# State-space loop: weighted states kept in PSUM, diagonals by ScalarE, and eight of 64 units weighted by GpSimd

### Which function is being tuned?

```python
def _L1_attn_a_ref(hidden_states, W_in, conv_w, conv_b, W_x, W_dt, b_dt, A_log, D, W_out):
    D_IN = 1024
    N = 16
...
    dt = jax.nn.softplus(ts @ W_dt.T + b_dt)
    A = -jnp.exp(A_log.astype(jnp.float32))

    def step(state, inp):
        dt_t, B_t, C_t, u_t = inp
        dA = jnp.exp(dt_t[..., None] * A)
        state = state * dA + (dt_t * u_t)[..., None] * B_t[:, None, :]
        y = jnp.einsum('bdn,bn->bd', state, C_t)
        return (state, y)
...
    y = ys.transpose(1, 0, 2) + x * D
    y = y * jax.nn.silu(gate)
    return y @ W_out.T
```

### Which lines change?

The result of the scan of an odd unit that VectorE weights goes into PSUM, over the unit's decays, and the product with C goes back to the slot. ScalarE may write the next decays into that buffer only after the product, and has to clear its first column again. Units with `u % 8 == 3` (8 of 64) keep their state in the slot and are multiplied by C on GpSimd. The first drive waits for all 8 tiles of the input products. The first half's diagonals are made by ScalarE (16 activations of 128 x 128), after the gates; those of the second half stay on GpSimd.

```diff
--- before.py
+++ after.py
@@ -204,6 +204,10 @@
 
         return self.slots[u % 5].rearrange("p (j n) -> p j n", j=2)
 
+    def state(self, u):
+
+        return self.unit(u) if on_tensor(u) or on_gpsimd(u) else self.decay(u)
+
     def diagonals(self, k):
 
         return self.crep[:, 2 * k:2 * k + 2, :].rearrange("p x (t n) -> p x t n", t=NT)
@@ -215,7 +219,7 @@
 
 
 def on_gpsimd(u):
-    return False
+    return u % 8 == 3
 
 
 def held_upto(u):
@@ -1392,6 +1396,13 @@
                    ACT.Copy).then_inc(s.c_copied, 1)
     for j in range(2, NM):
         gate(j)
+    act.wait_ge(s.c_copied, 1)
+    for k in (0, 2):
+        for x in range(2):
+            for t in range(NT):
+                one = act.activation(m.diagonals(k)[:, x, t, :], m.ident[:, :], ACT.Identity,
+                                     scale=m.cT[:, t, 2 * k + x:2 * k + x + 1])
+        one.then_inc(s.diagonals, 1)
 
     def keep(j):
 
@@ -1415,7 +1426,11 @@
             if q < NM and k == 0:
                 act.wait_ge(s.dt_made, j + 1)
             if u >= 2:
-                act.wait_ge(s.scanned, u - 1)
+                if on_tensor(u - 2) or on_gpsimd(u - 2):
+                    act.wait_ge(s.scanned, u - 1)
+                else:
+                    act.wait_ge(s.weighted, swept_upto(u - 2))
+                    act.activation(m.decay(u)[:, :, 0:1], m.minus_half[:, 0:2].unsqueeze(2), ACT.Relu)
             for x in range(2):
                 n = 8 * half + 2 * k + x
                 one = act.activation(m.decay(u)[:, x, 1:S], m.dt[:, j, 1:S], ACT.Exp,
@@ -1437,13 +1452,10 @@
         pool.tensor_tensor(m.unit(u), m.unit(u), m.crep[:, 2 * k:2 * k + 2, :],
                            ALU.mult).then_inc(s.held_weighted, 1)
 
-    def diagonal(half, k):
-        n = 8 * half + 2 * k
-        if half:
-            pool.wait_ge(s.state_added, 4 * (NM - 1) + k + 2)
-        elif k == 0:
-            pool.wait_ge(s.inner_made, 2 * NM)
-            pool.wait_ge(s.c_copied, 1)
+    def diagonal(k):
+
+        n = 8 + 2 * k
+        pool.wait_ge(s.state_added, 4 * (NM - 1) + k + 2)
         for x in range(2):
             one = pool.tensor_tensor(m.diagonals(k)[:, x], m.ident[:, :].unsqueeze(1).to_broadcast([P, NT, P]),
                                      m.cT[:, :, n + x:n + x + 1].to_broadcast([P, NT, P]), ALU.mult)
@@ -1453,21 +1465,15 @@
     for u in range(units):
         q, k = divmod(u, 4)
         half, j = divmod(q, NM)
-        if half == 0 and k == 0:
-            pool.wait_ge(s.du_made, j + 1)
+        if u == 0:
+            pool.wait_ge(s.du_made, NM)
         pool.wait_ge(s.rep_b[k], 16 * (half + 1))
-        if u < 5:
-            pool.wait_ge(s.dt_made, (2, 4, 4, 4, 6)[u])
-        elif on_tensor(u - 5):
-            pool.wait_ge(s.state_turned, u - 5 + 2)
-        else:
-            pool.wait_ge(s.summed, summed_upto(u - 5))
+        if u >= 5:
+            pool.wait_ge(*((s.state_turned, u - 5 + 2) if on_tensor(u - 5) else (s.summed, summed_upto(u - 5))))
         pool.tensor_tensor(m.unit(u), m.xs[:, j, :].unsqueeze(1).to_broadcast([P, 2, S]),
                            m.brep[:, 2 * k:2 * k + 2, :], ALU.mult).then_inc(s.driven, 1)
-        if u in (2, 3):
-            diagonal(0, 2 * (u - 2))
         if u in (4 * NM + 2, 4 * NM + 4):
-            diagonal(1, u - 4 * NM - 2)
+            diagonal(u - 4 * NM - 2)
         if u >= 2 and on_gpsimd(u - 2):
             weight(u - 2)
 
@@ -1521,14 +1527,14 @@
             u = 4 * q + k
             dve.wait_ge(s.decays, u + 1)
             dve.wait_ge(s.driven, u + 1)
-            dve.tensor_tensor_scan(m.unit(u).rearrange("p j n -> p (j n)"),
+            dve.tensor_tensor_scan(m.state(u).rearrange("p j n -> p (j n)"),
                                    m.decay(u).rearrange("p j n -> p (j n)"),
                                    m.unit(u).rearrange("p j n -> p (j n)"), 0.0, ALU.mult,
                                    ALU.add).then_inc(s.scanned, 1)
             if not on_tensor(u) and not on_gpsimd(u):
                 dve.wait_ge(s.scanned, u + 1)
                 dve.wait_ge(s.rep_c[k], 16 * (half + 1))
-                dve.tensor_tensor(m.unit(u), m.unit(u), m.crep[:, 2 * k:2 * k + 2, :],
+                dve.tensor_tensor(m.unit(u), m.state(u), m.crep[:, 2 * k:2 * k + 2, :],
                                   ALU.mult).then_inc(s.weighted, 1)
             if k == 0 and q > NM:
                 read_out(q - 1 - NM)
```

### Where does the old version spend its time?

The page is one execution under the profiler, slowest core; times in us unless marked ns, Lnnn a source line. Parts: engine busy times, 40 slices in busy tenths (PEclk is TensorE's granted clock), DMA queues, the critical chain, the costliest instruction groups (busy, mean ns, idle before and its releaser), DMA issues.

```text
span 3850.0 us, 45817 instructions
## 1 busy us (share of the span) xinstructions
PE 3336.6 (87%) x17108; PEld 1672.3 (43%) x17152; DVE 2474.4 (64%) x3153; ACT 1614.7 (42%) x2827; POOL 1067.8 (28%) x752
## 2 busy tenths in 40 slices
PE   0997898899988988999789889998898897998999
PEld 0442334554523345545234455452244554544544
DVE  7646449976465499754554897555548984563654
ACT  0343536523435365234363653243626532443523
POOL 5010007840100078401000685001015941101010
PEclk6898999998989989989999899898998998989999
DMA  4210000022200000122000001320001013022020
GB/s 133 78 71 10 1 1 33 34 73 84 71 10 1 1 33 33 69 88 71 10 1 1 34 33 61 96 71 10 1 1 34 34 38 85 13 67 76 7 62 12
DMA packets 138681, 158.13 MB, mean 41 GB/s; under 512 B 49885, under 2 KB 99801, under 8 KB 138329
## 3 DMA queue, kind: packets, MB, share of 16 engines
q1 hardware_dynamic: 138457, 155.09, 12.6%
HBM read 101.43 MB, written 11.27 MB: 29 GB/s over the span
## 4 chain that ended last, share of the span: by engine, by line
PE 57%; DVE 20%; issue 11%; ACT 6%; DMA 3%; SPq 2%; POOL 0%; DVEq 0%; ACTq 0%; another core or an unknown queue 0%; POOLq 0%
DVE arena L1524 8%; PE banks L648 7%; PE banks L631 6%; PE banks L599 6%; PE banks L1111 4%; PE banks L1247 4%; DVE row_max L704 3%; PE banks L952 3%; PE banks L806 3%; DMA arena<-in_wo 3%; PE banks L419 2%; DVE xn L1524 2%; ACT arena L767 2%; PE banks L1101 2%; PE banks L1160 2%
## 5 line engine op out<-in xcount | busy, mean ns | idle before, releaser
L767 ACT ACTIVATE arena<-banks 128x512 f32<-128x512 f32 (+1 forms) x1216 | 652.4, 576 | 571.9 <-PE banks L634 355.9
L704 DVE TENSOR_REDUCE row_max<-banks 128x1 f32<-128x384 f32 (+4 forms) x960 | 739.6, 793 | 236.8 <-PE banks L602 150.2
L1465 POOL TENSOR_TENSOR arena<-arena 128x1024 f32<-128x1024 f32 x204 | 546.1, 2692 | 385.9 <-DMA arena<-state_rows 233.7
L398 POOL TENSOR_SCALAR ln_rstd<-ln_mean_var 128x1 f32<-128x1 f32 x112 | 42.2, 377 | 2128.7 <-DVE ln_mean_var L354 2128.7
L599 PE MATMUL banks<-arena 96*128 96x128 bf16 (+2 forms) x1504 | 471.5, 363 | 99.3 <-DVE arena L1008 39.8
L631 PE MATMUL banks<-arena 128*128 128x512 bf16 (+4 forms) x1524 | 449.6, 335 | 39.1 <-ACT arena L767 21.3
L1524 DVE TENSOR_TENSOR_SCAN arena<-banks,arena 128x1024 f32<-128x1024 f32 x204 | 458.8, 2270 | 5.5 <-ACT banks L1421 5.5
L1421 ACT ACTIVATE banks<-arena,A 128x511 f32<-128x511 f32 x512 | 332.4, 685 | 301.8 <-DVE arena L1524 228.1
L648 PE MATMUL banks<-arena 128*32 128x512 f32 (+3 forms) x3072 | 326.4, 498 | 0.9
L599 PEld LDWEIGHTS banks<-arena 96*128 96x128 bf16 (+1 forms) x1536 | 146.2, 103 | 394.8 <-DVE row_max L704 219.2
L1313 PE MATMUL banks<-arena 128*128 128x128 f32 x2048 | 258.1, 279 | 51.4 <-ACT arena L1407 51.4
(11 more groups left out here) (198 smaller groups left out, 4903.5 us busy)
## 6 DMA issues: line engine op xcount, KB each, us to landing
arena<-arena SPq DMA_DIRECT2D x312, 128.0 KB
arena<-state_rows SPq DMA_DIRECT2D x48, 512.0 KB, 3.5
arena<-in_W_inT SPq DMA_DIRECT2D x8, 2048.0 KB, 11.4
arena<-in_W_outT SPq DMA_DIRECT2D x4, 2048.0 KB, 11.1
arena<-in_x SPq DMA_DIRECT2D x4, 1024.0 KB, 5.8
arena<-in_wq SPq DMA_DIRECT2D x4, 1024.0 KB, 5.4
arena<-in_wk SPq DMA_DIRECT2D x4, 1024.0 KB, 7.9
arena<-in_wv SPq DMA_DIRECT2D x4, 1024.0 KB, 10.1
```

What stands on the lines that cost most here:

```text
L704: dve.tensor_reduce(m.mx[:, hg % 2, v:v + a.pair * tile.heads], scores, AX.X, ALU.max).then_inc(a.maxed, 1)
L767: act.activation(a.probs[:, i % SLOTS, tile.all()], m.bank[:, a.second_bank(i), tile.all()], ACT.Exp, scale=a.scale).then_inc(a.exped, 1)
L1465: pool.tensor_tensor(m.unit(u), m.xs[:, j, :].unsqueeze(1).to_broadcast([P, 2, S]), m.brep[:, 2 * k:2 * k + 2, :], ALU.mult).then_inc(s.dr ...
```

### What were the times without the change?

| | before |
|---|---|
| median of 3 runs | 3852.25 us (3843.1 to 3852.87) |
| the profiled execution's own time | 3851.74 us |
| its span | 3850.0 us |
| mean granted TensorE clock, share of full speed | 0.94 |
| PE busy | 3336.6 us (87%) |
| DVE (VectorE) busy | 2474.4 us (64%) |
| ACT (ScalarE) busy | 1614.7 us (42%) |
| POOL (GpSimd) busy | 1067.8 us (28%) |
| scans, L1524, 256 in all | mean 2270 ns |
| odd units times C on DVE, L1531, the 104 of them that lie in the arena | 199.0 us, mean 1913 ns |
| drives on POOL, L1465, the 204 of them that lie in the arena | 546.1 us, mean 2692 ns |

### What was predicted before the run?

VectorE was taken to bound the loop, with TensorE close behind; 9 us in the second half, 3 in the first and 1 ahead of the loop make 13 us a pass, 52 over four passes: 3800 us, range 3772 to 3830.

### Did it help?

New time over old: 0.9844, so faster.

| | before | after |
|---|---|---|
| median (runs) | 3852.18 us (3843.1 to 3852.87, 4 runs) | 3790.84 us (3787.46 to 3791.66, 4 runs) |
| ratio, 95% interval | | 0.9844 [0.9827, 0.9862] |
| span of the profiled execution | 3850.0 us | 3785.7 us |
| mean granted TensorE clock | 0.94 | 0.938 |

The kernel became 61 us (1.6%) faster; 3800 us, 3772 to 3830, had been forecast. Four lines of the page after: engine busy times, the chain that ended last by engine, and the rows of GpSimd's drives and VectorE's scans in SBUF (busy us, mean ns | idle before, releaser).

What follows compares the result with a forecast made beforehand.

Steps and rivals of the forecast that it cites:

- VectorE bounds the loop, and TensorE soon would: In the loop: about 30 us of VectorE's 205 a pass go; gain 9 us in the second half, 3 in the first.
- the product from PSUM takes a steady 1.25 to 1.35 us: VectorE's product with C, 1.91 us in the mean, loses about 0.6 us at each of 24 products a pass.
- eight products a pass taken from VectorE help, 1.91 us each: In the loop: the 8 products a pass that go to GpSimd relieve VectorE of the whole 1.91 us each.
- its other side: GpSimd becomes the limit, holding up TensorE's sum and next drives 2.5 us at 32 units: some 3890 us; slower, chance 0.05.
- the later first drive and ScalarE's diagonals gain 1 us a pass: Ahead of the loop: VectorE ends some 6 us sooner, 16 small activations take back 3.7; 1 us counted.

### Why the forecast held, and which of its steps did not

**The main cause.** The block runs four times (four passes), each with 64 units (128 channels with two of the 16 states each) in two halves; the state of each odd unit is multiplied by C. The kernel became 61 us faster because VectorE's products with C no longer read two SBUF operands, and so no longer exclude GpSimd's drives. Before, a product took 1.22 to 3.27 us (mean 1.91) and a drive (GpSimd's input times B for a unit) 2.69 us in the mean; after, every product takes 1.225 us and a drive 2.36. With the products put back in SBUF, and everything else of the change kept, a product took 1.22 to 8.45 us (mean 2.23) and a drive 2.66, and the kernel took 3862.0 us, 0.3% more than the kernel before (ratio 1.003 [1.0016, 1.0044]). So the operand in PSUM alone is worth 72 us by the two ratios (1.003 less 0.9844, of 3852 us), and the rest of the change, with the products in SBUF, costs about 12. With no unit on GpSimd the operand is worth 79 us: with all 32 products of a pass on VectorE from PSUM, and the new start, which by itself gains nothing that can be told, the kernel took 3768.7 us (ratio 0.9794).

**Step: VectorE bounds the loop, and TensorE soon would.** Right in kind, but the size came out by luck. The prediction gave VectorE about 30 us of relief a pass and counted on 12 us of time, since TensorE had only 13.4 and 18.3 us of idle time in the two halves. VectorE's busy time fell by 152 us in the kernel, 38 a pass, 32 of it in the products; the time from first to last scan of the first pass fell from 207.2 to 193.1 us, 14.1. By half: from the first scan to the last read of the accumulator (PSUM bank 6, into which TensorE adds all units) in the first half 98.2 us became 92.9, and from there to the last scan 109.0 became 100.2. So 5.3 and 8.8 us, where 3 and 9 had been counted. But with all 32 products on VectorE from PSUM the two stretches are 93.5 and 94.7 us: the operand by itself gave 4.8 and 14.3, and GpSimd's units took 5.5 of it back. What TensorE could give back had been counted some 7 us a pass too low, GpSimd's cost had been left out, and the two errors nearly cancelled.

That TensorE's sequence of transposes, ScalarE's copies and sums is what remains was tested: with VectorE's 24 remaining products a pass left out (118 us of work) the kernel took 3768.3 us, and with no products at all 3749.0 us, and the first half was not shortened by it at all (78.3 us between the first and the last read of the accumulator in both). With no products, TensorE was busy for 68.6 of 75.0 us there and waited 6.4 for ScalarE's copies, and for nothing else. In the second half VectorE's products still cost 5.6 us a pass (94.7 us with all 16 of that half on VectorE, 89.2 with none), of 19.6 us of work.

**Step: the product from PSUM takes a steady 1.25 to 1.35 us.** Right that it is steady, and a little quicker: 1.224 to 1.226 us in all 96.

**Step: eight products a pass taken from VectorE help, 1.91 us each.** This step failed, although the total came out near. The sum of VectorE's relief was read as gain up to TensorE's limit, whoever took the work. With all 32 products on VectorE, from PSUM, the kernel took 3768.7 us (ratio 0.9794), 19 to 22 us less than with eight of them on GpSimd. VectorE had the time: it waits for TensorE 19.6 us in the second half of the first pass of the changed kernel. GpSimd's product takes 2.36 us where VectorE's takes 1.225, stands in line behind drives and diagonals, and TensorE needs it before it can go on. The prediction had this as its other side, a hold-up of 2.5 us at each of 32 units (eight in each of four passes) and 3890 us in all; the mechanism exists, but mostly at one unit a pass, and it was not put into the sum of the forecast.

**Where that cost lies.** Just after the change of halves GpSimd makes the second half's diagonals and a drive before the product of unit 35, the fourth unit of that half, so TensorE runs dry. Busy time by stretch in the changed kernel (us; PE, PEld, DVE, ACT, POOL busy; granted TensorE clock as a share of full speed):

```profile
709.70:711.84 2.14, 0.00 (x1) 0.01 (x1) 0.00 (x0) 0.72 (x2) 2.14 (x2) 1.00 0.00 0
711.84:715.10 3.26, 3.26 (x6) 1.37 (x7) 0.01 (x1) 0.00 (x0) 3.26 (x2) 0.59 0.00 0
```

TensorE does nothing for 2.14 us, and then the granted clock is 0.59, that is mostly the lower of its two levels (1.2 and not 2.4 GHz): four matmuls that take 1.88 us elsewhere take 3.22. VectorE stands still meanwhile (0.00 and 0.01 us busy). The page TensorE: Matmul & The Clock Gate of the Trainium skill, in its part on the clock gate, has these two levels and idleness as what brings the lower one. The trace agrees so far as the low clock comes right behind idle time; but in the kernel before, waits of TensorE of 2.09 to 2.10 us were followed by the same matmuls at 0.86 to 1.00, so what decides between the two is not shown. In all four passes of the changed kernel the wait was 2.14 or 2.15 us and the four matmuls took 2.63 to 3.22 us. With that one unit a pass given back to VectorE the kernel took 3780.1 us, 10 to 11 us less, and the same four matmuls took 1.88 us without a wait. The rest of the cost lies behind it in the second half: from the last read of the accumulator in the first half to the last scan it is 99.6 to 100.2 us in the changed kernel, 96.5 without unit 35, 94.7 without any unit on GpSimd. Of the last 1.8 us, 1.3 are seen as TensorE's waits for two of GpSimd's other products. In the first half the units on GpSimd cost nothing (78.3 us between the reads in all three kernels).

**Step: the later first drive and ScalarE's diagonals gain 1 us a pass.** About right in the trace and without weight in the time. VectorE's work ahead of the loop ended 0.3 us after the start of ScalarE's last gate (its SiLU ahead of the loop's exponentials), against 7.1 before (6 us had been counted); the 16 small activations took 4.77 us (3.7 had been estimated), and the first scan started 0.63 us sooner after that gate than before. With the old start put back the kernel took 3790.2 us against 3790.8. The interference at the start was real, but ScalarE's diagonals filled nearly all the time that it had cost.

### What carries over to other kernels?

Where VectorE and GpSimd run side by side and an instruction's duration spreads far above its minimum, look which of its operands lie in SBUF: moving one of two inputs to PSUM took the spread away here, without making the instruction itself faster, and sped up the other engine too. Moving work to a slower engine did not pay here in either form: with the products in SBUF, where VectorE was the limit, the eight units on GpSimd cost about 12 us, and with the products from PSUM, where VectorE's waits pointed at TensorE, 19 to 22; the moved work was a later arrival for TensorE, which needed it. And test the parts of a combined change one by one, for a total near the forecast can hide two errors: here one part gained 72 to 79 us, one cost 12 to 22, and one did nothing that can be told.

### What did the runs show of the hardware that was not expected?

- A TensorE wait of 2.14 us was followed by matmuls at a granted clock of 0.59, while in the kernel before a wait of 2.03 us that ended at 754.43 us was followed by the same four matmuls in 1.98 us, at full clock, and waits of 2.09 to 2.10 us by a clock of 0.86 to 1.00. What decides is not shown. A wait on TensorE can so cost more than its own length: here 2.14 us and then 1.34 us more for the four matmuls (3.22 less 1.88).
- VectorE's scan costs almost the same into PSUM as into SBUF (2286 and 2279 ns), and the product from PSUM and SBUF within 1 ns as much as from SBUF twice undisturbed (1225 and 1224 ns).
